# A last node stage moved into a gathering attention layer, and masks made on TensorE and ScalarE instead of VectorE, in a four-layer graph network

## What was changed

- Layer 3 gets the node work of the last stage. From the ninth pair of groups on, VectorE does one block of nodes per pair: `normed` of the block before and `weighted` after the adds of the even group, `spread` after those of the odd one. ScalarE does `lifted` (an exponential) and `root` (a square root). SyncE loads the block's state and stores its result.
- The separate stage remains for inputs whose edges lie outside the expected bounds. `edge_buckets` counts the tiles that come too late for their block, and the count joins the flag that selects this path.
- Layer 2 makes its masks by eight matmuls over five rows per group (`spread` in `near_pe`) and `Relu(1 - value)` on ScalarE (`ramp`). The comparison on VectorE goes.

```diff
--- before.py
+++ after.py
...
+LAG3 = 8
...
+        edge_buckets(nc, T)
         edge_indices_far(nc, A, T)
-        edge_buckets(nc, T)
...
-        edge_layer3(nc, T)
-        node_after3(nc, T, tiles, A["b3"], out)
+        edge_layer3(nc, A, T, tiles, out)
+        node_after3_far(nc, T, tiles, A["b3"], out)
...
-            nc.vector.tensor_copy(T.far[:], count[0:1, 0:1])
+            nc.vector.tensor_copy(T.far_f[:], count[0:1, 0:1])
...
+            nc.gpsimd.iota(due[:], [[1, TG // (2 * NL)], [0, 2 * NL]], base=1 - LAG3, channel_multiplier=0,
+                           allow_small_or_imprecise_dtypes=True).then_inc(s_due, 1)
...
+                    nc.vector.scalar_tensor_tensor(early[:], due[:], float(NBK), ps_b[0:1, 0:TG], ALU.min,
+                                                   ALU.is_gt).then_inc(s_due, 1)
+            dve.wait_ge(s_due, 2)
+            nc.vector.reduce_sum(outside[:, 0:1], early[:], axis=AX.X).then_inc(s_due, 1)
+            dve.wait_ge(s_due, 3)
+            nc.vector.tensor_tensor(outside[:, 1:2], outside[:, 0:1], T.far_f[:], ALU.add).then_inc(s_due, 1)
+            dve.wait_ge(s_due, 4)
+            nc.vector.tensor_scalar(T.far[:], outside[:, 1:2], float(EP), None, ALU.min)
...
 
             def sources(g, h):
                 sp.wait_ge(s_agg, g + 1)
+                sp.dma_start(offs[:, h, :], T.off_rows[:, ds(g * G * P, G * P)]).then_inc(s_of[h], 16)
                 sp.dma_start(isrc4[:, h, :], A["src_cols"][:, ds(g * G, G)]).then_inc(s_ix[h], 16)
...
 
             def sums(g, b, h, us):
                 for u in us:
+                    if u % 4 == 0:
+                        pe.wait_ge(s_hot, g * 2 + u // 4 + 3)
                     if u == 0:
-                        pe.wait_ge(s_hot, g + 1)
                         pe.wait_ge(s_agg, g + 3)
                     pe.wait_ge(s_tile[h][u], (b + 1) * 16)
                     done = nc.tensor.matmul(ps_a[:, h % 2, 0:H], hot[:, h % 2, u, :], xs4[:, h, u, :], start=(u == 0),
                                             stop=(u == G - 1))
                 if us[-1] == G - 1:
                     done.then_inc(s_red, 1)
+
+            def spread(g, b, h):
+                pe.wait_ge(s_of[h], (b + 1) * 16)
+                for half in range(2):
+                    pe.wait_ge(s_hot, g * 2 + half + 1)
+                    for u in range(4):
+                        e = (half * 4 + u) * P
+                        done = nc.tensor.matmul(ps_o[:, half, u * P:(u + 1) * P], offs[:, h, e:e + P], T.apart[:],
+                                                start=True, stop=True)
+                    done.then_inc(s_spread, 1)
...
-            def pair(p, b, hh):
+            def pair(p, b, hh, last=False):
                 j, k = slot(p, hh)
                 g, h = p * 2, hh * 2
                 sums(g, b, h, range(0, G // 2))
                 if since(p, 1):
                     aligned(g - 1, (h + 3) % 4)
+                spread(g + 1, b, h + 1)
                 if since(p, LAG + 1):
                     project(j - 1)
                 sums(g, b, h, range(G // 2, G))
                 sums(g + 1, b, h + 1, range(0, G // 2))
                 aligned(g, h)
+                if not last:
+                    spread(g + 2, b + hh, (h + 2) % 4)
                 sums(g + 1, b, h + 1, range(G // 2, G))
                 if since(p, LAG):
                     turn(j, k)
 
             pe.wait_ge(s_wc, 1)
+            spread(0, 0, 0)
...
+            def ramp(g, h):
+                for half in range(2):
+                    act.wait_ge(s_spread, g * 2 + half + 1)
+                    nc.scalar.activation(hot[:, h % 2, half * 4:half * 4 + 4, :].rearrange("p u f -> p (u f)"),
+                                         ps_o[:, half, :], ACT.Relu, bias=one[:], scale=-1.0).then_inc(s_hot, 1)
...
-            def pair(p, b, hh):
+            def pair(p, b, hh, last=False):
                 j, k = slot(p, hh)
                 if since(p, 1):
                     kept(p * 2 - 1, hh * 2 + 3)
+                ramp(p * 2 + 1, hh * 2 + 1)
                 if since(p, LAG + 1):
                     turned(j - 1)
                     projected(j - 1, 1 - k)
                 if since(p, LAG):
                     root(j)
                 kept(p * 2, hh * 2)
-
+                if not last:
+                    ramp(p * 2 + 2, hh * 2 + 2)
+
+            act.wait_ge(s_one, 1)
+            ramp(0, 0)
...
             def masks(g, h):
-                dve.wait_ge(s_red, g + 1)
                 dve.wait_ge(s_sh, g + 1)
                 dve.sem_inc(s_go, 1)
-                nc.vector.tensor_tensor(hot[:, h % 2], T.iota_row[:, None, :].to_broadcast([P, G, P]),
-                                        T.off_f[:, ds(g * G, G)][:, :, None].to_broadcast([P, G, P]),
-                                        ALU.is_equal).then_inc(s_hot, 1)
                 nc.vector.tensor_tensor(move[:, h % 2], T.iota_row[:, None, :].to_broadcast([P, 2, P]),
                                         T.shift[:, ds(g * 2, 2)][:, :, None].to_broadcast([P, 2, P]),
                                         ALU.is_equal).then_inc(s_move, 1)
@@ -2264,7 +2312,7 @@
             if_near(dve, T, lambda: near_dve(dve), lambda: far_dve(dve))
 
 
-def edge_layer3(nc, T):
+def edge_layer3(nc, A, T, tiles, out):
...
+            def quad(b, load, store):
                 for h in range(4):
                     g = b * 4 + h
+                    if h % 2 == 0 and load and load(h // 2):
+                        rows_of(b * 2 + h // 2 - LAG3, h // 2)
+                    if h % 2 == 0 and store and store(h // 2):
+                        result(b * 2 + h // 2 - LAG3 - 3, (h // 2 + 1) % 2)
                     sp.wait_ge(s_pay, g * 2 + 2)
                     sp.sem_inc(s_go, 1)
                     sp.dma_start(idst[:, h, :], T.dst_i[:, ds(g * W, W)]).then_inc(s_ix[h], 16)
@@ -2304,8 +2371,37 @@
                     sp.sem_inc(s_go, 1)
                     sp.dma_start(rowl[:, h % 2, :], bcast_rows(T.lo_rows[ds(g * W * P, W * P)], P)).then_inc(s_ld[h % 2], 16)
 
-        @block.gpsimd
-        def _(pool):
+            def rows_of(j, k):
+                sp.wait_ge(s_free, j + 1)
+                sp.sem_inc(s_go, 1)
+                sp.dma_start(x[:, k:k + 1, :], tiles(T.x3_tab)[:, ds(j, 1), :]).then_inc(s_x[k], 16)
+
+            def result(j, k):
+                sp.wait_ge(s_norm, j + 1)
+                sp.sem_inc(s_go, 1)
+                sp.dma_start(tiles(out)[:, ds(j, 1), :], yhat[:, k:k + 1, :]).then_inc(s_out[k], 16)
+
+            if not nodes:
+                with sp.Fori(0, Q) as b:
+                    quad(b, None, None)
+                return
+            for hd in range(HEADS):
+                sp.dma_start(bias[:, hd * DOUT:(hd + 1) * DOUT], bcast_rows(A["b3"], P)).then_inc(s_b, 16)
+            for k in range(2):
+                sp.sem_inc(s_out[k], 16)
+            with sp.Fori(0, START) as b:
+                quad(b, None, None)
+            quad(START, lambda hh: True, None)
+            quad(START + 1, lambda hh: True, lambda hh: hh == 1)
+            with sp.Fori(START + 2, Q - 1) as b:
+                quad(b, lambda hh: True, lambda hh: True)
+            quad(Q - 1, lambda hh: hh == 0, lambda hh: True)
+            result(NBK - 2, (NBK - 2) % 2)
+            result(NBK - 1, (NBK - 1) % 2)
...
-            with act.Fori(0, LAST) as b:
+
+            def lifted(j):
+                act.wait_ge(s_neg, j + 1)
+                nc.scalar.activation(ex[:], neg[:], ACT.Exp).then_inc(s_ex, 1)
+
+            def root(j):
+                act.wait_ge(s_var, j + 1)
+                nc.scalar.activation(rstd[:, 1:2], rstd[:, 0:1], ACT.Sqrt).then_inc(s_sqrt, 1)
+
+            def pair(b, node):
                 turned(b * 2 + 1, b, 1)
                 weights(b * 2, 0)
                 straight(b * 2 + 1, 1)
+                if node:
+                    lifted(b - LAG3)
                 turned(b * 2 + 2, b + 1, 0)
                 weights(b * 2 + 1, 1)
                 straight(b * 2 + 2, 0)
+                if node:
+                    root(b - LAG3)
+
+            if not nodes:
+                with act.Fori(0, LAST) as b:
+                    pair(b, False)
+            else:
+                with act.Fori(0, LAG3) as b:
+                    pair(b, False)
+                with act.Fori(LAG3, LAST) as b:
+                    pair(b, True)
...
-            def group(g, b, h4, start=False, last=False):
+            def weighted(j, k):
+                nc.vector.tensor_scalar(den[:, 0:1, :], T.acc[:, ds(j, 1), HD:PAY], 1e-12, None, ALU.max).then_inc(s_d, 1)
+                dve.wait_ge(s_d, j * 2 + 1)
+                nc.vector.reciprocal(den[:, 1, :], den[:, 0, :]).then_inc(s_d, 1)
+                dve.wait_ge(s_d, j * 2 + 2)
+                dve.sem_inc(s_go, 1)
+                nc.vector.tensor_tensor(v[:, 0, :].rearrange("p (u k d) -> p u k d", u=1, k=HEADS),
```

(223 more changed lines are left out.)

## The program it belongs to

```python
...
    def _L2_gnn_ref(x, edge_index, W, b):
...
        h = x @ W
...
        norm = dinv[src] * dinv[dst]
        out = jax.ops.segment_sum(norm[:, None] * h[src], dst, num_segments=N) + b
        return jax.nn.leaky_relu(out, negative_slope=0.2)

    def _L3_gnn_ref(h, W, Wl, Wr, b, edge_index):
...
        x = h @ W
        el = x @ Wl.T
        er = x @ Wr.T
        src, dst = (edge_index[0], edge_index[1])
        e = el[src] + er[dst]
        e = jnp.exp(jax.nn.leaky_relu(e, negative_slope=0.2))
        rowsum = jax.ops.segment_sum(e, src, num_segments=N)
        w = e / jnp.maximum(rowsum, EPS)[src]
        heads = [jax.ops.segment_sum(w[:, hd:hd + 1] * x[dst], src, num_segments=N) for hd in range(H)]
        out = jnp.stack(heads, axis=1)
        out = jax.nn.elu(out + b)
        return out.reshape(N, H * x.shape[1])
...
    x = _layernorm(x + _L0_gnn_ref(x, edge_index, edge_weight, edge_attr_64, L0_gnn_ln_g, L0_gnn_ln_b, L0_gnn_Wq, L0_gnn_bq, L0_gnn_Wk, L0_gnn_bk, L0_gnn_Wv, L0_gnn_bv, L0_gnn_Wo, L0_gnn_bo, L0_gnn_Wdk, L0_gnn_bdk, L0_gnn_Wdv, L0_gnn_bdv), axis=-1)
    x = _layernorm(x + _L1_gnn_ref(x, edge_attr_20, L1_gnn_Wf1, L1_gnn_bf1, L1_gnn_Wf2, L1_gnn_bf2, L1_gnn_Wu1, L1_gnn_bu1, L1_gnn_Wu2, L1_gnn_bu2, L1_gnn_gamma, L1_gnn_beta, edge_index), axis=-1)
    x = _layernorm(x + _L2_gnn_ref(x, edge_index, L2_gnn_W, L2_gnn_b), axis=-1)
    x = _layernorm(x + _L3_gnn_ref(x, L3_gnn_W, L3_gnn_Wl, L3_gnn_Wr, L3_gnn_b, edge_index), axis=-1)
```

## Baseline

| what | value |
|---|---|
| time, median of 3 runs | 6299.92 us (6299.6 to 6301.73) |
| profiled execution, its own time | 6305.05 us |
| its span in the trace | 6303.4 us |
| busy: TensorE (PE) | 5037.1 us (80%) |
| busy: VectorE (DVE) | 3411.8 us (54%) |
| busy: ScalarE (ACT) | 2812.1 us (45%) |
| busy: GpSimd (POOL) | 3637.3 us (58%) |
| mean granted TensorE clock | 0.862 |

### One profiled run, no edit

How to read it: one execution, slowest core, us unless ns; L and a number is a source line. 1 busy time by engine, 2 the same in 40 slices (tenths; PEclk the granted TensorE clock), 3 DMA queues, 4 the chain that set the end, 5 groups by cost and what they waited for, 6 DMA issues and landing times. The chain is left out here.

```text
span 6303.4 us, 102948 instructions
## 1 busy us (share of the span) xinstructions
PE 5037.1 (80%) x23791; PEld 3740.1 (59%) x23792; DVE 3411.8 (54%) x7805; ACT 2812.1 (45%) x5349; POOL 3637.3 (58%) x3636
## 2 busy tenths in 40 slices
PE   4679999999976999999799966777777677777760
PEld 2346666666644888888688854444444455555550
DVE  8458888888833444444388552333333344444437
ACT  0248888888813777777500241000000244444432
POOL 1137777777612777777600015777777677777760
PEclk9789999999956999999999977888887777777775
DMA  0668777777776777777699423444444333333362
GB/s 27 202 191 222 215 220 217 219 218 217 201 253 211 226 221 222 222 224 224 193 306 307 142 86 105 118 122 120 122 120 122 92 82 82 80 80 82 82 61 84
DMA packets 518962, 1030.45 MB, mean 163 GB/s; under 512 B 155197, under 2 KB 230561, under 8 KB 518889
## 3 DMA queue, kind: packets, MB, share of 16 engines
q0 software_dynamic: 210016, 555.38, 31.6%
q1 hardware_dynamic: 308873, 474.24, 25.0%
HBM read 786.78 MB, written 241.58 MB: 163 GB/s over the span
## 5 line engine op out<-in xcount | busy, mean ns | idle before, releaser
L1056 POOL DMA_INDIRECT e_kv<-kv_tab,e_isrc x832 | 874.0, 1050 | 325.5 <-issue 226.7
L2314 POOL DMA_INDIRECT e_xr<-xr_tab,e_idst x928 | 875.6, 944 | 318.1 <-issue 282.2
L1507 POOL DMA_INDIRECT msg_tab<-e_msg,e_ipos x832 | 833.6, 1002 | 310.7 <-issue 221.5
L2025 POOL DMA_INDIRECT e_xs<-hs_tab,e_isrc x832 | 836.4, 1005 | 266.2 <-issue 253.2
L2043 PE MATMUL e_ps_m<-e_xs,e_hot 128*128 128x256 f32 x1664 | 639.5, 494 | 286.6 <-DMA e_xs<-hs_tab,e_isrc 282.6
L1548 PE MATMUL e_ps_f<-e_w,e_hid 128*128 128x256 f32 x3328 | 797.8, 383 | 0.0
L2348 PE MATMUL e_ps_m<-e_pay,e_hot 128*128 128x260 f32 x1856 | 620.0, 506 | 97.1 <-DVE acc L2445 97.1
L2043 PEld LDWEIGHTS e_ps_m<-e_xs,e_hot 128*128 128x128 f32 x1664 | 322.6, 228 | 557.0 <-DMA e_xs<-hs_tab,e_isrc 457.4
L1548 PEld LDWEIGHTS e_ps_f<-e_w,e_hid 128*128 128x128 f32 x3328 | 610.6, 193 | 67.8
L2348 PEld LDWEIGHTS e_ps_m<-e_pay,e_hot 128*128 128x128 f32 x1856 | 471.4, 261 | 223.2 <-DVE acc L2445 114.3
L2151 DVE TENSOR_TENSOR e_hot<-iota_row,off_f 128x1024 f32<-128x1024 f32 x104 | 127.6, 1227 | 690.3 <-PE e_ps_s L2053 671.4
(11 more groups left out here) (348 smaller groups left out, 10839.3 us busy)
## 6 DMA issues: line engine op xcount, KB each, us to landing
c_mg<-msg_tab SPq DMA_DIRECT2D x116, 1032.0 KB
e_rowl<-lo_rows SPq DMA_DIRECT2D x116, 512.0 KB
e_ea<-in_ea20T_dram SPq DMA_DIRECT2D x416, 128.0 KB
e_rowd<-dstf_rows SPq DMA_DIRECT2D x104, 512.0 KB
msg_tab<-pad SPq DMA_DIRECT2D x110, 258.0 KB, 4.5
e_ea<-in_ea64T_dram SPq DMA_DIRECT2D x104, 256.0 KB
e_win<-qs_tab SPq DMA_DIRECT2D x104, 256.0 KB
e_win<-x1s_tab SPq DMA_DIRECT2D x104, 256.0 KB, 3.0
```

The costliest lines, as they stand in the source:

```text
L1056: pool.indirect_dma_start(kv2[:, h % 2, u, :], None, T.kv_tab, bass.IndirectOffsetOnAxis(isrc[:, h, u:u + 1], 0)).then_inc(s_tile[h % 2][u ...
L1507: pool.indirect_dma_start(T.msg_tab, bass.IndirectOffsetOnAxis(ipos[:, h, u:u + 1], 0), msg[:, h % 2 * G + u, :], None).then_inc(s_sent[h ...
L2025: pool.indirect_dma_start(xs4[:, h, u, :], None, T.hs_tab, bass.IndirectOffsetOnAxis(isrc4[:, h, u:u + 1], 0)).then_inc(s_tile[h][u], 16)
L2314: pool.indirect_dma_start(xr[:, h, u, :], None, T.xr_tab, bass.IndirectOffsetOnAxis(idst[:, h, u:u + 1], 0)).then_inc(s_tile[h], 16)
```

## A guess before measuring

GpSimd's gathers were taken to pace the third and fourth layers, with the fourth's VectorE-ScalarE ring slightly slower after the change. The terms -139 (stage removed), +39 (ring) and +4 (setup) gave -96 us: 6205 us, range 6150 to 6275.

## On the chip

Change in run time: -2.3%.

The changed kernel takes 6152.23 us (6150.08 to 6158.27, 4 runs) against 6299.76 us: a ratio of 0.977, 95% interval 0.9758 to 0.9782. That is 147.5 us less; 96 us less were forecast, and 6152 lies at the lower edge of the range, 6150 to 6275.

A forecast was written before the change was run, and what follows sets the result against it.

The forecast's parts named there:

- the case that the moved work costs nothing at all: Fourth layer: if the VectorE-ScalarE ring stays under the gathers' pace, the time is 6165 us; no chance stated.
- The removed stage: After the fourth layer: about 146 us of separate last stage go, some 7 stay, a gain of 139 us.
- The new masks: Third layer: work moves from VectorE to TensorE and ScalarE, none of which paces it; expected gain nothing.
- The ring in the fourth layer: VectorE and ScalarE wait for each other, 20.7 us per pair of groups, a little above the gathers' 19.96 us.
- What the ring costs: Fourth layer: some 0.8 us per block over 49 blocks, 39 us given back, estimated.
- One table load in the ring: Fourth layer, per pair of groups: one table load of 1.28 us that cannot hide, counted in the 20.7 us.
- The setup, 4 us: Setup of the changed kernel: adds about 4 us.

## Review

### Why the prediction was right in direction and short in size

The main cause of the 147 us is that the last node stage no longer stands behind the layer: from the last gather to the end the traces show 178.6 us before and 36.9 after, 141.7 less. With that move alone, the masks of the third layer as before, the kernel took 6193.5 us against 6304.0 on the same chip, 110 us less; in the traces of the two kernels the move is the 141.7 us less 24.9 that the fourth layer (layer 3) grew and 7.2 that its entry grew, which is 109.6. The rest is a shorter third layer (layer 2), 38.5 us, which the prediction had at nothing. That the time still lies inside the range, 6150 to 6275, is luck: 6152 is below the 6165 that was given for the case that the moved work costs nothing at all, so the range held it by its width and not by a reason.

- **The removed stage.** About 146 us behind the last add of the fourth layer were to go and some 7 to stay, a gain of 139. Measured: the last add ended at 6157.0 of 6303.4 us before; now it ends at 6151.0 and the span at 6156.7, so 5.7 stay. This step held.
- **The new masks, "I expect nothing from them".** This step failed. It argued that VectorE, TensorE and ScalarE don't pace the third layer, and that GpSimd does. GpSimd does pace it, but the old mask was one of the things that made GpSimd slow. A gather issued while VectorE compared two SBUF operands took up to 1.98 us instead of 0.95, and the mean of 832 gathers was 1005 ns; with the masks made by TensorE and ScalarE it is 959. With the old comparison put back alone, the mean was 1011 ns and the kernel took 6193.5 us. With the old comparison still there, equally long, but reading one operand from PSUM, it was 952 ns and 6145.0 us. So it is the two SBUF operands, and not the VectorE time, that cost the 38 us. The hint stood in the profile before: the prediction took 1.31 us for a gather and its gap in the third layer and 1.25 in the fourth as they stood and did not ask where the difference came from. The slower gather had a median of 946 and a longest of 1975 ns, so some of them were held up.
- **The Trainium skill on this** (SBUF — State Buffer, "Who interferes with whom") says that a VectorE instruction with two SBUF inputs contends with a GpSimd instruction that reads SBUF. These runs agree: 1.63 us for a gather under such a comparison, 0.95 us when one input lies in PSUM. The gather reads its list of rows from SBUF; that it is this read that waits was not tried by itself.
- **The ring in the fourth layer.** VectorE needs ScalarE's exponential before it can weight the gathered rows, and ScalarE's square root needs VectorE's variance first. The two were said to wait for each other like this over 20.7 us per pair of groups, against 19.96 us for its sixteen gathers. The trace shows 20.71 to 20.80 in most pairs. The step held.
- **What the ring costs.** 39 us were forecast as 0.8 over 49 blocks; the time from the first to the last gather grew by 24.9. The product is nearly right for the pairs (0.77 us each), but about 13 us come back at the end: the last three pairs take 80.6 us in the kernel before, because transfers are late there, and 67.3 in the changed one, where they have arrived by the time that the lagging layer asks for them. With ScalarE's square root moved behind the next mask passes, all work kept, the pairs fell to 20.15 us, the stage lost 10.4 us, and those last three pairs took 81.6 us again.
- **One table load in the ring.** It was counted at 1.28 us, and the trace shows it there (5517.62, 1.28 us); the other load of each pair runs while ScalarE waits. The Trainium skill (ScalarE: Activation LUTs, "What ACT_TABLE_LOAD costs") states about 1283 ns for the load, which is the mean in these traces, and about 1380 ns of drain beside it, which does not show here: ScalarE stood idle for 0.26 us ahead of the load.
- **The setup, 4 us.** The time up to the third layer grew by 1.4 us, and the entry into the fourth layer by 7.2. There the four loads of the bias now stand in the queue ahead of the first row lists; that they are the cause was not tried alone.

The sum as measured: -141.7 - 38.5 + 24.9 + 7.2 + 1.4 = -146.7 us, against -139 + 0 + 39 + 4 = -96. The two misses, 38.5 and 14, point the same way, which put the time at the edge of the range.

### What to carry to other kernels

When an engine issues without a pause, ask what its instructions wait for inside: a mean well above the median, or a longest twice the median, can be time to be won, as it was here, and a look at what the other engines run under the long ones suggests the cause. If VectorE must work beside indirect gathers, let one of its operands lie in PSUM, which here was worth as much as moving the masks to two other engines. The stage that was moved into the waits of another cost about what its chain of waits, added up per iteration, exceeded the pace of the layer, and late transfers at the end hid part of that.

### What the runs showed of the hardware that was not expected

- A VectorE instruction with two fp32 operands in SBUF (1.23 us) holds up a gather that starts under it until it ends: in the run with the old comparison put back, 80 of 84 gathers that started with more than 0.13 us of it to go ended 0.82 to 0.83 us after it, so that 0.95 became 1.63 us in one and the longest took 1.97. With one operand in PSUM next to nothing is held up: the 101 gathers with the comparison running 0.13 us after their start lost 0.34 us in all, against 48.1 us for the 101 with both in SBUF.
- Two operands are not the only case. The plain copy that clears the accumulator in the third layer reads one operand in SBUF and writes SBUF (mostly 0.29 us), and in the changed kernel all 11 gathers that started with more than 0.13 us of it to go ended 0.80 to 0.84 us after it, as under the comparison. Under the statistics pass of the layer norm, which reads one operand too, none of 11 did, and none of 45 under the adds that read PSUM. Why the copy differs is not shown.
- In the fourth layer, the payload and the adds read PSUM, and there no gather of the kernel before was above 961 ns. After the change 62 of 928 are above 980 ns; 57 of them had a node pass with both operands in SBUF running 0.13 us after their start, and the mean rises from 944 to 951 ns.
